# Routed tiles of four parts with a whole float32 up-projection, and units with two pairs of banks

### Which function is being tuned?

```python
def _L0_gnn_ref(x, adj, weight, w_ih, w_hh, b_ih, b_hh):
    A = (adj != 0).astype(x.dtype)
    h = x
    for i in range(weight.shape[0]):            # 3 layers
        m = jnp.einsum('bnd,de->bne', h, weight[i])
        aggr = jnp.einsum('bst,bsd->btd', A, m)
        h = _gru_cell(aggr, h, w_ih, w_hh, b_ih, b_hh)
    return h

def _L0_ffn_ref(x, Wg, bg, W1, b1, W2, b2):     # E = 8 experts, H = 256, K = 2
    gate_scores = x @ Wg + bg
    _, idx = jax.lax.top_k(gate_scores, K)
    mask = jax.nn.one_hot(idx, E, dtype=x.dtype).sum(axis=-2)
    xf = x.reshape(-1, Dv)
    mf = mask.reshape(-1, E)
    h = jax.nn.gelu(jnp.einsum('td,edh->teh', xf, W1) + b1[None], approximate=False)
    y = jnp.einsum('teh,ehd->ted', h, W2) + b2[None]
    out = jnp.einsum('ted,te->td', y, mf)
    return out.reshape(Bv, Sv, Dv)

x = x + _L0_gnn_ref(_layernorm(x), adj, ...)
x = x + _L0_ffn_ref(_layernorm(x), Wg, bg, W1, b1, W2, b2)
```

### What was edited?

The parts of a tile are 128 rows, four to a tile, each with an expert of its own; there are 22 and 10 tiles instead of 24 and 12. The up-projection of the tiles is one float32 product in place of three float32r products; VectorE copies each part's raw weight (with its bias beside it) instead of the split halves, and no longer makes the low half of the rows. Expert numbers are loaded with one multi-value load, and ScalarE loads none. The split of the weights, needed only by the units now, moves from the seventh graph into the second stretch of tiles. The units get two pairs of banks for the hidden layer (UD), their up-projection runs two units ahead, and the first of them is put into the last tile's step. Some routing steps of the second stretch come one step earlier.

```diff
-SUB = 256
+SUB = 128
 PARTS = CH // SUB
...
+        UD = [[bank(3), bank(6)], U]
...
-        w1_all = A[1][:, 0:4, :].rearrange("p t n -> p (t n)").rearrange("p (e w) -> p e w", e=E)
-        w1_raw = mem.over("w1_raw", [P, E, HC * P], F32, "stage")[:, :, :]
+        RW = HC * P + HC
+        w1_raw = mem.over("w1_raw", [P, E, RW], F32, "A1")
...
+        w1 = [mem.over(f"w1_{i}", [P, PARTS, RW], F32, "A1", 8 * K - (2 - i) * 4 * RW * 4) for i in range(2)]
-        xT_hi, xT_lo = ag_hi, ag_lo
+        xT = [mem.over(f"xT{i}", [P, CH], F32, f"ag_hi{i}")[:, :] for i in range(2)]
...
         AT = (...,
-              {"last": (0, 1), "norm": 2, "apply": 4, "result": (6, 7), "scores": 9})
+              {"last": (0, 1), "norm": 2, "apply": 4, "result": (5, 6), "scores": 8})
...
     # ScalarE, a tile
-                    nc.scalar.activation(xT_hi[turned_at(s, m)][:, :], XT[turned_at(s, m)], ACT.Copy).then_inc(x_hi, 1)
+                    nc.scalar.activation(xT[turned_at(s, m)], XT[turned_at(s, m)], ACT.Copy).then_inc(x_turned, 1)
...
-                    e = [nc.values_load(of(tab_e, PARTS * m + h), engines=[ENGINE.Activation], min_val=0, max_val=E - 1) for h in range(PARTS)]
...
                         for h in range(PARTS):
-                            ins = nc.scalar.activation(g[p][c][:, part(h, SUB)], U[c][:, part(h, SUB)], ACT.Gelu, bias=bias[h][:, 0, c:c + 1])
+                            ins = nc.scalar.activation(g[p][c][:, part(h, SUB)], U[c][:, part(h, SUB)], ACT.Gelu, bias=w1[p][:, h, HC * P + c:HC * P + c + 1])
...
     # ScalarE, a unit
-                    nc.scalar.activation(gd[k][c], U[c], ACT.Gelu, bias=b1_all[:, at:at + 1]).then_inc(d_gelu, 1)
+                    nc.scalar.activation(gd[k][c], UD[k][c], ACT.Gelu, bias=w1_raw[:, e, HC * P + c:HC * P + c + 1]).then_inc(d_gelu, 1)
...
     # VectorE, a tile
-                    nc.vector.tensor_tensor(xT_lo[j][:, :], XT[j], f32(xT_hi[j][:, :]), ALU.subtract).then_inc(x_lo, 1)
...
-                        ins = nc.vector.tensor_copy(w1[k][:, h, :], f32(w1_all[:, bass.ds(e, 1), :].rearrange("p o c -> p (o c)")))
+                        ins = nc.vector.tensor_copy(w1[k][:, h, :], w1_raw[:, bass.ds(expert[m][h], 1), :].rearrange("p o c -> p (o c)"))
...
+                if s == 1 and 0 <= i < E:
+                    split_first(i)
...
     # TensorE, a tile
                         for h in range(PARTS):
-                            hi, lo = w1[p][:, h, P * c:P * c + P], w1[p][:, h, HC * P + P * c:HC * P + P * c + P]
-                            for i3, (w, v) in enumerate(((hi, xT_hi), (hi, xT_lo), (lo, xT_hi))):
-                                ins = nc.tensor.matmul(U[c][:, part(h, SUB)], w, v[j][:, part(h, SUB)], start=(i3 == 0), stop=(i3 == 2))
+                            ins = nc.tensor.matmul(U[c][:, part(h, SUB)], w1[p][:, h, P * c:P * c + P], xT[j][:, part(h, SUB)],
+                                                   start=True, stop=True)
...
+                if s == 1 and m == M - 1:
...
+                    unit_up(0)
...
     # TensorE, a unit
                 for c in range(HC):
-                    need(pe, d_gelu, HC * u + c - 1)
+                    need(pe, d_gelu, HC * (u - 2) + c + 1)
                     hi, lo = w1_all[:, e, P * c:P * c + P], w1_all[:, e, HC * P + P * c:HC * P + P * c + P]
                     for j, (w, v) in enumerate(((hi, xd_hi), (hi, xd_lo), (lo, xd_hi))):
-                        ins = nc.tensor.matmul(U[c], w, v[:, c2, :], start=(j == 0), stop=(j == 2))
+                        ins = nc.tensor.matmul(UD[k][c], w, v[:, c2, :], start=(j == 0), stop=(j == 2))
...
             for u in range(len(UNITS)):
...
                 unit_down(u)
...
-                if u + 1 < len(UNITS):
-                    unit_up(u + 1)
+                if u + 2 < len(UNITS):
+                    unit_up(u + 2)
```

More of the change, by code:

```diff
@@ L145, in gnn_ffn @@
         XT, U, TRF = [bank(0), bank(3)], [bank(1), bank(4)], bank(7)
-        SELT, BIAS = [bank(0), bank(7)], [bank(3).rearrange("p (t d) -> p t d", t=CT), bank(6).rearrange("p (t d) -> p t d", t=CT)]
+        SELT, BIAS = [bank(0), bank(7)], [bank(i).rearrange("p (t d) -> p t d", t=CT) for i in (0, 7)]
+        UD = [[bank(3), bank(6)], U]
         Y = [bank(5).rearrange("p (t d) -> p t d", t=CT), bank(2).rearrange("p (t d) -> p t d", t=CT)]
@@ L223, in gnn_ffn @@
         tile_no_i = mem.over("tile_no_i", [P, MOST], I32, "xr0")
-        full_i = mem.over("full_i", [P, KT], I32, "xr0", 256)
-        edges_i = mem.over("edges_i", [P, E], I32, "xr0", 512)
+        full_i = mem.over("full_i", [P, KT], I32, "xr0", 512)
+        edges_i = mem.over("edges_i", [P, E], I32, "xr0", 1024)
         K = T * N * 4 // 8
-        w1_all = A[1][:, 0:4, :].rearrange("p t n -> p (t n)").rearrange("p (e w) -> p e w", e=E)
-        w1_raw = mem.over("w1_raw", [P, E, HC * P], F32, "stage")[:, :, :]
-        w2_all = mem.over("w2_all", [P, E, HC, P], F32, "A1", 4 * K)
+        RW = HC * P + HC
+        w1_raw = mem.over("w1_raw", [P, E, RW], F32, "A1")
+        w2_all = mem.over("w2_all", [P, E, HC, P], F32, "A1", E * RW * 4)
+        tab_x = mem.over("tab_x", [P, M * PARTS], I32, "A1", E * (RW + HC * P) * 4)
+        tab_e = mem.over("tab_e", [P, M * PARTS], I32, "A1", E * (RW + HC * P) * 4 + 512)
+        w1_all = A[0][:, 0:4, :].rearrange("p t n -> p (t n)").rearrange("p (e w) -> p e w", e=E)
         got = mem.over("got", [P, 2, T, TOP, P], F32, "stage")
         b2_all = mem.over("b2_all", [P, E, P], F32, "xn")
-        w1 = [hN_hi[1][:, :, :].rearrange("p (h t) d -> p h (t d)", h=2), hN_lo[1][:, :, :].rearrange("p (h t) d -> p h (t d)", h=2)]
+        w1 = [mem.over(f"w1_{i}", [P, PARTS, RW], F32, "A1", 8 * K - (2 - i) * 4 * RW * 4) for i in range(2)]
         g = [[rt[c][:, :] for c in range(HC)], [zt[c][:, :] for c in range(HC)]]
@@ L272, in __init__ @@
                 self.row_of = part("row_of", F32, MOST)
-                assert self.taken <= at + K
-        scratch = [Scratch("A1", 7 * K)] + [Scratch("xrT")] * (ROUNDS - 1)
+                assert self.taken <= 8 * K - 2 * 4 * RW * 4
+        scratch = [Scratch("A1", E * (RW + HC * P) * 4 + 1024)] * ROUNDS
         w_raw = rt[0][:, 0:384].rearrange("p (i e) -> p i e", i=3)
@@ L348, in gnn_ffn @@
         xt_full = sem("xt_full")
-        x_hi = sem("x_hi")
-        x_lo = sem("x_lo")
+        x_turned = sem("x_turned")
         w1_set = sem("w1_set")
@@ L413, in gnn_ffn @@
         RESULT_ROWS_AT = {0: 15, 1: 20}
-        PADS_AT = {1: {20: (0, 1), 21: (2, 3), 22: (4, 5), 23: (6, 7)}}
+        PADS_AT = {1: {19: (0, 1), 20: (2, 3), 21: (4, 5), 22: (6, 7)}}
         SUMS_AT = {0: ("G", 1), 1: ("F", FIRST_TILE[1] + 1), 2: ("F", FIRST_TILE[1] + 4), 3: ("F", FIRST_TILE[1] + 8),
@@ L443, in pad, with rows_of @@
                              zeros[:, :, :].to_broadcast([P, ST, P])).then_inc(padded, 16)
+            def rows_of(m):
+                return nc.values_load_multi_w_load_instructions(
+                    tab_x[0:1, PARTS * m:PARTS * m + PARTS], engines=[ENGINE.SP], min_val=0, max_val=SPARE,
+                    skip_runtime_bounds_check_because="the table is clamped to its range where it is made")[1]
             def step(s, n):
@@ L451, in step @@
                     sp.sem_inc(passed_by["sp"], 1)
-                    row = [nc.values_load(of(tab_x, PARTS * m + h), engines=[ENGINE.SP], min_val=0, max_val=SPARE) for h in range(PARTS)]
+                    row = rows_of(m)
                     if m == FIRST_TILE[r]:
@@ L481, in _ @@
                     sp.dma_start(x2[:, 2 * T:B * T, :], x.rearrange("b (t p) d -> p (b t) d", p=P)[:, 2 * T:B * T, :]).then_inc(x_in[2], 16)
-            sp.wait_ge(a_made, 8 * LAST)
-            sp.dma_start(w1_raw, W1.rearrange("e d h -> d e h")).then_inc(w1_in, 16)
             sp.wait_ge(ag_full, 6 * (LAST - 1))
+            sp.dma_start(w1_raw[:, :, 0:HC * P], W1.rearrange("e d h -> d e h")).then_inc(w1_in, 16)
+            for c in range(HC):
+                sp.dma_start(w1_raw[:, :, HC * P + c], b1[:, P * c:P * c + P].rearrange("e j -> j e"), allow_slow_non_contiguous=True).then_inc(w1_in, 16)
             sp.dma_start(w2_all[:, :, :, :], W2.rearrange("e (c h) d -> h e c d", h=P)).then_inc(w2_in, 16)
-            sp.dma_start(b1_all[:, :], b1.rearrange("e (c j) -> j (e c)", j=P), allow_slow_non_contiguous=True).then_inc(b1_in, 16)
             sp.wait_ge(tables_made, 4)
@@ L791, in _ @@
                 step(1, n)
+            unit(0)
             for c2 in range(2):
@@ L794, in _ @@
                 nc.scalar.activation(selT[:, c2, :], SELT[c2][0:E, :], ACT.Copy).then_inc(selT_made, 1)
-            for u in range(len(UNITS)):
+            for u in range(1, len(UNITS)):
                 unit(u)
@@ L969, in converts, with split_first @@
                         convert(b + 1, t)
[L971 to L976, removed]
+            def split_first(e):
+                dve.wait_ge(ag_full, 6 * B)
```

(57 more changed lines are left out.)

15 lines of the change are left out of this document (removed).

### Where does the old version spend its time?

The page is one execution under the profiler, slowest core; times in us unless marked ns, Lnnn a source line. Parts: engine busy times, 40 slices in busy tenths (PEclk is TensorE's granted clock), DMA queues, the critical chain, the costliest instruction groups (busy, mean ns, idle before and its releaser), DMA issues.

```text
span 712.5 us, 12321 instructions
## 1 busy us (share of the span) xinstructions
PE 650.5 (91%) x3689; PEld 549.3 (77%) x3689; DVE 510.5 (72%) x1199; ACT 334.4 (47%) x633; POOL 338.9 (48%) x336
## 2 busy tenths in 40 slices
PE   2899999999999999999999979898899988888786
PEld 1678788778778878878877769898887777877665
DVE  3567787997898898898788788767636767554233
ACT  2145437437437536635733765654433353732322
POOL 2112322256546636636637704601717757777720
PEclk9999999999999999999999999999999989998999
DMA  8411912212411511511342265753522256642221
GB/s 280 166 60 54 297 53 92 96 53 91 153 46 52 196 41 49 200 45 49 107 124 68 67 237 160 241 153 122 161 78 53 73 148 172 175 140 79 57 63 44
DMA packets 58622, 81.89 MB, mean 115 GB/s; under 512 B 9136, under 2 KB 44606, under 8 KB 58558
## 3 DMA queue, kind: packets, MB, share of 16 engines
q1 hardware_dynamic: 47952, 64.77, 28.0%
q0 software_dynamic: 7168, 14.69, 7.0%
q10 hardware_dynamic: 3438, 1.65, 0.9%
HBM read 57.76 MB, written 23.33 MB: 114 GB/s over the span
## 4 chain that ended last, share of the span: by engine, by line
PE 65%; DVE 13%; ACT 7%; POOL 4%; issue 4%; DMA 4%; DVEq 1%; ACTq 1%; SPq 0%; POOLq 0%
PE banks L1252 22%; PE banks L1245 17%; PE banks L1378 7%; PE banks L1423 5%; PE banks L1355 5%; PE banks L1209 3%; POOL got L603 3%; DMA x<-in_x_dram 2%; PE banks L1413 2%; PE banks L1228 2%; ACT rt L778 1%; ACT zt L778 1%; PE banks L1340 1%; DVEq L995 1%; ACT rt L714 1%
## 5 line engine op out<-in xcount | busy, mean ns | idle before, releaser
L584 POOL DMA_INDIRECT sorted_x<-xr,rows_now x112 | 114.5, 1023 | 90.0 <-DVEq L902 58.5
L1245 PE MATMUL banks<-A,hN_hi 128*128 128x512 f32 x384 | 153.6, 400 | 0.2
L1245 PE MATMUL banks<-A,hN_lo 128*128 128x512 f32 x384 | 150.3, 391 | 0.0
L603 POOL DMA_INDIRECT got<-sorted_y,slots x112 | 110.6, 987 | 53.3 <-issue 47.6
L571 POOL TENSOR_TENSOR zh<-zt,hT 128x512 f32<-128x512 f32 x42 | 55.1, 1312 | 168.7 <-ACT zt L716 168.6
L1245 PEld LDWEIGHTS banks<-A,hN_hi 128*128 128x128 f32 x384 | 72.3, 188 | 17.4 <-DVE hN_lo L963 2.8
L1245 PEld LDWEIGHTS banks<-A,hN_lo 128*128 128x128 f32 x384 | 72.4, 188 | 14.4
L702 ACT ACTIVATE ag_hi<-banks 128x512 fp32r<-128x512 f32 x48 | 28.6, 596 | 116.1 <-PE banks L1245 116.1
L1007 DVE TENSOR_TENSOR ag_lo<-banks,ag_hi 128x512 fp32r<-128x512 f32 x48 | 32.5, 688 | 43.8 <-ACT ag_hi L702 43.2
L1252 PE MATMUL banks<-hT_hi,wh_hi 128*128 128x512 f32 x144 | 60.0, 416 | 3.6 <-DVE hT_lo L828 2.4
L1252 PE MATMUL banks<-ag_hi,wi_hi 128*128 128x512 f32 x144 | 59.0, 410 | 2.6 <-DVE ag_lo L1007 2.6
(11 more groups left out here) (191 smaller groups left out, 1440.0 us busy)
## 6 DMA issues: line engine op xcount, KB each, us to landing
stage<-in_adj_dram SPq DMA_DIRECT2D x64, 512.0 KB, 4.4
xg<-sorted_x SPq DMA_DIRECT2D x72, 128.0 KB
sorted_y<-yo SPq DMA_DIRECT2D x36, 256.0 KB
out_dram<-x SPq DMA_DIRECT2D x7, 512.0 KB
sorted_x<-zeros SPq DMA_DIRECT2D x18, 128.0 KB
sorted_x<-xr,rows_now POOLq DMA_INDIRECT x112
got<-sorted_y,slots POOLq DMA_INDIRECT x112
x<-in_x_dram ACTq DMA_DIRECT2D x2, 512.0 KB, 7.7
```

Source lines behind the costliest of these rows:

```text
L584: nc.gpsimd.indirect_dma_start(out=sorted_x[round_of(b)], out_offset=bass.IndirectOffsetOnAxis(ap=rows_now[:, t, k:k + 1].bitcast(U32), ax ...
L603: nc.gpsimd.indirect_dma_start(out=got[:, q % 2, t, j, :], out_offset=None, in_=sorted_y[r], in_offset=bass.IndirectOffsetOnAxis(ap=y_rows ...
L1245: ins = nc.tensor.matmul(AG[c], h[:, t, :], A[b % 2 if b < LAST else 0][:, t, CH * c:CH * c + CH], start=(t == 0 and h is hidden(l, hN_hi) ...
```

### How long did it take before?

| | |
|---|---|
| median of 3 runs | 718.81 us (711.28 to 720.14) |
| profiled execution's own time | 714.26 us |
| its span | 712.5 us |
| mean granted TensorE clock | 0.98 |
| busy in the span: TensorE / VectorE / ScalarE / GpSimd | 650.5 / 510.5 / 334.4 / 338.9 us |
| stretch of 24 tiles, 418 to 520 us: TensorE / VectorE / ScalarE busy | 94.95 / 72.25 / 55.41 us |
| eighth graph, 520 to 577 us: the same | 54.03 / 36.72 / 23.04 us |
| stretch of 12 tiles, 577 to 637 us: the same | 52.45 / 38.85 / 29.28 us |
| units, 637 to 712 us: the same | 58.64 / 27.03 / 20.95 us |

### What was expected?

TensorE was taken to bound the tiles, with stalls behind VectorE, and a ring of 4.2 us the units. Gains of 6 + 7 + 10 = 23 us gave 696 us, between 682 and 712.

### What happened to the run time?

Run time went down by 4.5%.

The changed kernel takes 683.62 us (median of 4 runs, 681.34 to 684.91) where the kernel before takes 716.1 us (4 runs, 711.28 to 720.14): a ratio of 0.9546, with a 95% interval from 0.9472 to 0.9619. Its profiled execution took 684.91 us, its span is 683.2 us.

The account below looks back on a forecast made before the run.

Parts of the forecast that it names:

- the 23 of the sum: Whole kernel: 6 us from the first stretch, 7 from the second and 10 from the units, 23 us in all.
- The two paths: The change was said to act on the two stretches of routed tiles and on the sixteen units at the end.
- 6 us against 10.2: First stretch of tiles: fewer stalls behind VectorE's bursts were to give 6 us back.
- 7 against 4.8: Second stretch: behind the wait for GpSimd's scale four tiles are left instead of six, about 7 us.
- 11 against 13.5: Units: a second pair of banks hides the GELUs, 0.7 us times 15 is 11 us.
- the ring of a unit: Units: down-projection 2.05 us, three up products 0.71, two GELUs 1.33, a ring of 4.2 us; without it TensorE needs 3.5.
- TensorE's sum over the tiles: All tiles: up and down rise from 3.23 to 3.58 us a tile, 32 tiles instead of 36, 116 to 115 us.
- VectorE's relief: Tiles: VectorE loses the low half of x, 0.68 us a tile, and half of its weight copy's columns.
- The wait for GpSimd's scale: Second stretch: tiles up to the normalisation wait for the scale, behind GpSimd's gathers until 603 us; it does not move.
- The gathers: End of the kernel: GpSimd's last gathers, ending about 682 us, take some 1 us of the units' gain back.
- The way to slower: Tiles: a 128-column GELU costs as much as a 256-column one, ScalarE needs 4.4 us a tile; about 735 us, slower 0.06.
- The four register loads a tile: Tiles, in the slower case: four register loads a tile add to ScalarE's 4.4 us; no separate size given.

### Why the prediction came out as it did

The time moved as forecast and lay inside the range, at 683.6 us where 696 was the likeliest: a gain of 32 us, or 30 by the profiles, against the 23 of the sum. The gain has two parts of about the same size. The units no longer wait for their GELUs: with the second pair of banks alone the kernel before went from 717.0 to 697.6 us (13.7 us by the profiles), and with one pair again the changed kernel was 11.2 us slower. The tiles give the rest, 14 us by the medians and 16 by the profiles, mostly since TensorE no longer stands idle behind VectorE (10.0 to 2.8 us in the first stretch); one VectorE operation per tile put back took 7.3 us of it. The two paths were named rightly. The terms missed both ways, 6 us against 10.2, 7 against 4.8 and 11 against 13.5, so a part of the total's nearness is luck. Point by point:

**The units: the mechanism was right, and a size was off.** The prediction took the ring of a unit (down 2.05 us, three products up 0.71, two GELUs 1.33) as the limit (it called the three products the last ones; they are the first three, and the last three run under the GELUs), and a second pair of banks as what hides the GELUs. The term that was mis-sized is TensorE's own time of a unit, put at 2.05 + 1.42 = 3.5 us: it is 3.16. The sixteen records of the down-projection take 2.05 us behind the idle time of 0.78 us that the ring itself made, and 1.78 us without it; that the difference is a refill of TensorE is an inference. It makes 15 times 0.3 us. The stage fell from 68.3 to 51.7 us, of which 1.4 us, one up-projection, only moved into the second stretch, and what comes behind the last down-projection's start grew by 1.7: 13.5 us are left, against the 11 forecast.

**TensorE's sum over the tiles was put at about nothing, and the parts of that sum were not nothing.** The up-projection costs 1.79 us a tile in place of 1.44, and there are 32 tiles in place of 36; the 0.4 us in which each tile is transposed was left out, and with it the sum falls by about 3 us (36 tiles of 3.65 us to 32 of 4.02). With 36 tiles of 256-row parts and all else changed, the kernel took 684.35 us, within 0.7 of the whole change (2.9 us by the profiles). So the smaller parts add little, but two effects stand against each other in it: with fewer tiles the two stretches are 8.1 us shorter together, and more work runs at TensorE's lower clock, which makes the units 3.4 us longer and the start of the tiles slower. The changed kernel's mean granted clock was 0.981 to 0.986, that of the kernel with 256-row parts 0.991 to 0.996. The prediction had no term for the clock.

**The stalls in the tiles: the direction was right, one reason was wrong.** The prediction gave the first stretch 6 us for fewer stalls behind VectorE. TensorE's idle time there fell by 7.2 us, from 10.0 to 2.8, and its busy time by 3.0, together the 10.2 us. VectorE's relief was to come from the low half and from half of the weight copy's columns. The low half is gone (0.68 us a tile). The copy did not shrink: four parts of 258 columns are 1032 columns a tile where two of 512 were 1024, and it took 0.93 us a tile in place of 0.79; the bias rows, now in four parts, took 0.89 in place of 0.75. Only with 256-row parts did the copy halve (0.52 us). What the prediction did not count is the expert numbers: in the first stretch before, 5.8% of the chain of waits, 6.3 us, were single loads of them on VectorE's queue (L995), against 2.5% for the low half; one load of all four took 0.345 us where two single ones took 1.02 with their arithmetic. Single loads put back in the kernel with 256-row parts made its first stretch 1.3 us longer.

That VectorE's work per tile held TensorE up is shown by putting it back: one VectorE operation of 128x512 per tile takes the changed kernel to 690.95 us if TensorE waits for it, and to 688.48 us (one run) if nobody does, with 5.8 and 4.7 us of it in the first stretch. It is not the whole cause. In both of these runs VectorE was busy for 3.6 us a tile, more than the 3.3 of the kernel before, and TensorE stood idle for 6.1 and 5.6 us, not 10.0. With 36 tiles of 256-row parts, the old loads of expert numbers and the operation, the first stretch took 110.4 us, as long as before the change (109.1), but with 5.6 us of idle time and more TensorE work. The cheaper loads or narrower copies, or the longer TensorE time per tile, which leaves VectorE more room, cover the other 4 us; the runs do not separate them. Of the 5.8 us by which that last kernel stays below the units' change alone (655.1 against 660.9 us, start-up left out), 3.3 are in the units, 48.3 against 51.6 us, with a granted clock of 1.00 against 0.94 there.

**The second stretch gave 4.8 us, not 7.** The wait for GpSimd's scale did stay where it was: it began 26.2 us behind the first sum's gather before (603.15 - 576.96) and 25.9 us after (593.24 - 567.31). The tiles behind it are fewer, as said. But 1.4 us of an up-projection moved in, and with fewer steps the selection of the experts was no longer ready when TensorE came to it: it stood 3.4 us idle at the end of the stretch, and two of the first units ran at half speed. The prediction had not looked at what the end of the stretch waits for.

**The gathers take back about what was said.** About 1 us was forecast; without the last sixteen of them the kernel is 1.65 us faster, 1.5 us by the profiles from the first sum's gather on.

**The way to slower did not come.** It needed a GELU of 128 columns as dear as one of 256; it takes 0.389 against 0.474 us. Eight in a row overlap, and held ScalarE for 2.17 us a tile, where four of 256 columns had held it for 1.57; that fits under TensorE's 4.0. The four register loads a tile did not come either: one load takes all four numbers.

### What carries over to other kernels?

Where an engine's work stands in a ring with another engine's, its time in the ring is not its time without it: here sixteen records took 2.05 us behind a wait and 1.78 us without, so breaking the ring gave more than the waits that the chain showed. An engine at 70% of busy time can still hold the bottleneck up where its work comes in bursts; the test is to put a piece of work back with nobody waiting for it. Compare then the bottleneck's idle time and its granted clock, and not the length of the stage alone: two stretches of 110 us were made here of different parts. And when a stretch becomes shorter, look at what was hidden under its last steps, since it comes out at the next stage.

### What did the runs show of the hardware?

TensorE's clock fell late in busy work, which the prediction had not reckoned with. In the changed kernel the granted clock was 1.00 from 640 to 677 us and 0.84 on average from 618 to 640 us, a mixture of the two levels 2.4 and 1.2 GHz. Behind 3.40 us of idle time the sixteen float32 records of the first unit took 3.67 us; those of the second unit took 3.51, with no idle time between the two, and later ones 1.95. The Trainium skill ("TensorE: Matmul & The Clock Gate", Part 1: The HAM clock gate) says that "the default state is throttled, and activity releases the throttle"; the trace agrees, and shows that this wait cost about as much again in slow work as it lasted. The length of a wait does not tell by itself whether the clock falls: in the kernel before it fell behind waits of 1.90 and 2.14 us (at 491.52 and 506.64 us; the sixteen records of the down-projection behind the first took 3.42 us in place of 1.79), and not behind one of 2.69 us (at 415.75).

A float32 product of 128x128 by 128 columns shows as two records of 0.11 us each in the tiles (16 in 1.79 us), and one of 256 columns as two of 0.22 (8 in 1.73 us): halving the columns of a float32 product, with twice as many products, cost TensorE only 3%, while three float32r products of 256 columns took 1.44 / 4 = 0.36 us against 0.43 for the one float32 product.

On VectorE's queue a single load of an expert number took 0.30 us for the load, 0.19 for the arithmetic behind it and 0.02 for its check, two of them a tile; one load of four numbers took 0.345 us, and one of two numbers, with parts of 256 rows, 0.530.
